# Row maxima from key differences for a quarter of the pairs, and value products in halves of 256 queries

**Profile.** One profiled execution on the slowest core, in us unless ns is written; L12 is line 12 of the kernel. 1 busy time (PEld: TensorE's weight loads), 2 busy tenths in 40 slices (PEclk: granted clock), 3 DMA queues, 4 the chain that ended last, 5 costly groups with the idle time before them and its releaser, 6 DMA issues.

```text
span 1761.1 us, 28293 instructions
## 1 busy us (share of the span) xinstructions
PE 1612.2 (92%) x10680; PEld 476.7 (27%) x10680; DVE 1313.5 (75%) x2618; ACT 987.9 (56%) x1173; POOL 718.7 (41%) x460
## 2 busy tenths in 40 slices
PE   7899999999999999995999499999999999999995
PEld 3232323333332323221444211111111111111122
DVE  5767666666757666742566599999999999999965
ACT  3444555445454545442555307777777777777774
POOL 3577887888787888886233100000000000000012
PEclk8999999999999999997999658999999999999998
DMA  5100000000000000000012520111111211111000
GB/s 114 34 11 13 14 12 9 13 13 8 20 7 14 14 14 13 14 13 17 18 37 59 155 43 10 30 28 30 40 24 24 42 24 24 25 24 24 1 2 24
DMA packets 76217, 46.42 MB, mean 26 GB/s; under 512 B 22158, under 2 KB 74930, under 8 KB 76082
## 3 DMA queue, kind: packets, MB, share of 16 engines
q1 hardware_dynamic: 74738, 43.38, 11.5%
q10 hardware_dynamic: 1344, 1.25, 0.2%
HBM read 25.66 MB, written 9.31 MB: 20 GB/s over the span
## 4 chain that ended last, share of the span: by engine, by line
PE 26%; DVE 18%; ACT 4%; DMA 2%; issue 2%; SPq 1%; POOL 0%; DVEq 0%; ACTq 0%; POOLq 0%
DVE maxpart L1908 16%; PE ps_o L1804 10%; PE ps_r L1766 6%; ACT probs L1725 3%; PE ps_h L1151 3%; PE ps_e L1794 2%; DMA qrows<-maxrow 2%; PE ps_h L1161 1%; PE ps_r L1783 1%; PE ps_g L1246 0%; SPq L1647 0%; DVE prod L1391 0%; PE ps_r L1849 0%; PE ps_u L1172 0%; PE ps_j L1197 0%
## 5 line engine op out<-in xcount | busy, mean ns | idle before, releaser
L1908 DVE TENSOR_REDUCE maxpart<-ps_r 128x1 f32<-128x512 f32 x1024 | 634.5, 682 | 25.6 <-PE ps_r L1766 24.0
L1725 ACT ACTIVATE probs<-ps_e 128x1024 f32<-128x1024 f32 x512 | 504.9, 1023 | 194.3 <-PE ps_e L1794 189.3
L369 POOL TENSOR_TENSOR acc<-acc,probs 128x1024 f32<-128x1024 f32 (+3 forms) x256 | 503.4, 1966 | 76.6 <-ACT probs L422 55.1
L422 ACT ACTIVATE probs<-ps_e 128x1024 f32<-128x1024 f32 (+1 forms) x320 | 285.9, 902 | 369.6 <-PE ps_e L591 123.7
L1766 PE MATMUL ps_r<-krows,qrows 60*128 60x512 bf16 x1024 | 347.1, 402 | 50.0 <-DVE maxpart L1908 17.9
L608 PE MATMUL ps_o<-probs,v 128*64 128x512 f32 (+3 forms) x1280 | 307.7, 560 | 0.2 <-ACT pv_raw L429 0.2
L1690 POOL TENSOR_TENSOR rstd<-veps,power 128x4 f32<-128x4 f32 x8 | 8.1, 1013 | 699.8 <-DVE veps L1958 699.8
L698 DVE TENSOR_REDUCE maxpart<-ps_x 128x2 f32<-128x1024 f32 x192 | 234.5, 1221 | 74.7 <-PE ps_x L516 74.7
L1794 PE MATMUL ps_e<-qrows,krows 62*128 62x512 bf16 x1024 | 279.0, 386 | 3.0 <-DMA qrows<-maxrow 1.3
L1804 PE MATMUL ps_o<-probs,v 128*9 128x512 f32 x2048 | 269.5, 599 | 12.4 <-ACT probs L1725 12.3
L1766 PEld LDWEIGHTS ps_r<-krows,qrows 60*128 60x128 bf16 x1024 | 79.9, 94 | 466.5 <-DVE maxpart L1908 348.3
(11 more groups left out here) (309 smaller groups left out, 1391.7 us busy)
## 6 DMA issues: line engine op xcount, KB each, us to landing
qrows<-q_rows SPq DMA_DIRECT2D x64, 192.0 KB
rbc<-rden SPq DMA_DIRECT2D x128, 64.0 KB, 2.1
q_rows<-parts_q SPq DMA_DIRECT2D x24, 128.0 KB, 2.4
k_rows<-parts_k SPq DMA_DIRECT2D x24, 128.0 KB, 2.4
krows<-k_rows SPq DMA_DIRECT2D x16, 192.0 KB, 5.0
w_rows<-parts_w SPq DMA_DIRECT2D x6, 256.0 KB, 2.3
qrows<-a_rows SPq DMA_DIRECT2D x64, 24.0 KB
qrows<-w_rows SPq DMA_DIRECT2D x64, 24.0 KB
```

Source lines behind the costliest of these rows:

```text
L369: pool.tensor_tensor(acc[:, u % 2, :, o:], acc[:, u % 2, :, o:], probs[:, turn % RING, :, o:], ALU.add)\
L422: act.activation(probs[:, turn % RING, :, o:], ps_e[:, turn % 2, :, o:], ACT.Exp, scale=1.0 / math.sqrt(D0))\
L1725: act.activation(probs[:, HG * (turn % 2) + hh], ps_e[:, e % 2], ACT.Exp).then_inc(s_ex, 1)
L1908: dve.reduce_max(maxpart[:, at:at + 1], ps_r[:, k, :], AX.X).then_inc(s_bf[k], 1)
```

**Timings so far.**

- time, median of 3 runs: 1764.58 us (1761.78 to 1764.82)
- the profiled execution: 1762.89 us, span 1761.1 us
- busy over the span: PE 1612.2, DVE 1313.5, ACT 987.9, POOL 718.7 us
- first block of the maxima at: 1011.2 us
- 1100 to 1200 us: PE 93.27, DVE 95.67, ACT 75.40, POOL 0.00 us busy, granted TensorE clock 1.00
- 1030 to 1050 us (blocks ahead of the turns): PE 20.00, DVE 20.00, ACT 1.56 us busy, granted clock 0.50

**Task.**

```python
q = jnp.einsum(...)   # 16 heads, D = 8, keys and queries of all 2048 tokens
scores = jnp.einsum('bhqd,bhkd->bhqk', q, k) / jnp.sqrt(jnp.float32(D))
scores = scores + G   # G = -(j - P)**2 * 2 / Z**2, a row of it for each head and query
probs = jax.nn.softmax(scores, axis=-1)
ctx = jnp.einsum('bhqk,bhkd->bhqd', probs, v)
```

**Change tried.** Of two score blocks a and b over different keys, the row maximum of both is the maximum of b + relu(a - b). For some pairs TensorE now makes a - b in one matmul over 124 rows: `nrows` holds the keys of the upper rows as they are, those of the lower rows negated, and zeros in the four rows between. ScalarE puts its Relu into `over`; VectorE adds that to block b, still in PSUM, and takes the maximum in one instruction, in place of two reductions. One pair of the four in each turn is done so, and 32 pairs of the 72 blocks ahead of the turns. The order of the blocks in a turn becomes 0, 3, 2, 1, 4, 5, 6, 7, with 0 the difference and 1 the block that joins it. GpSimd and ScalarE prepare `nrows`; small DMAs write zeros.

The value products are issued in halves of 256 queries, four groups of four heads a turn instead of two, each between the two blocks that follow a head's scores. In the first turn after a unit's start they begin one head later.

```diff
+    zrow = l1.enter_context(nc.sbuf_tensor("zrow", [1, 1, KB], BF16))
+    s_z = l1.enter_context(nc.semaphore("s_z"))
...
-            sp.wait_ge(s_cr, 5)
+            sp.wait_ge(s_cr, 6)
+            for row in range(R_M, 64):
+                sp.dma_start(qrows[row:row + 1].rearrange("a u c h (x n) -> a (u c h x) n", n=KB),
+                             zrow[0:1, :, :].to_broadcast([1, 3 * 2 * HG, KB])).then_inc(s_z, 16)
...
+        nrows = sb("nrows", [P, 2, HG, HALF], BF16)
+        over = sb("over", [P, 2, QC], F32)
+        larger = sb("larger", [P, 2, QC], BF16)
...
-            return [("max", b) for b in range(first, min(first + LEAD, NU * BU))]
+            return [("max", first + n) for n in (0, 3, 2, 1, 4, 5, 6, 7) if first < NU * BU]
...
+        DIFF = {b: n for n, b in enumerate([b for b in range(2 * NC, BU + LEAD) if b % 2 == 0] +
+                                           [b for b in range(BU + LEAD, NU * BU) if b % (2 * NC) == 0])}
+        DIFF_OF = {b + 1: n for b, n in DIFF.items()}
+        RING_OF = {op[1]: op[2:] for op in ALL if op[0] == "max"}
+        JOINS = sorted(DIFF_OF)
...
+            def negate_k(g):
+                pool.wait_ge(s_k[g % 2], 16 * NQ * (g // 2 + 1))
+                rows = slice(64, 64 + R_M)
+                pool.tensor_scalar(nrows[rows, g % 2], krows[rows, g % 2], -1.0, None, ALU.mult).then_inc(s_neg, 1)
+                pool.wait_ge(s_neg, g + 1)
+
+            def copy_k(g):
+                pool.wait_ge(s_k[g % 2], 16 * NQ * (g // 2 + 1))
+                pool.tensor_copy(nrows[0:R_M, g % 2], krows[0:R_M, g % 2]).then_inc(s_cpy, 1)
+                pool.wait_ge(s_cpy, g + 1)
+
+            copy_k(0)
...
+            for g in range(1, NG):
+                negate_k(g)
+                copy_k(g)
...
+            def positive(b):
+                n, (k, m) = DIFF[b], RING_OF[b]
+                act.wait_ge(s_bp[k], m + 1)
+                if n >= 2:
+                    k1, m1 = RING_OF[JOINS[n - 2]]
+                    act.wait_ge(s_bf[k1], m1 + 1)
+                act.activation(over[:, n % 2, :], ps_r[:, k, :], ACT.Relu).then_inc(s_bf[k], 1)
...
+            act.wait_ge(s_k[0], 16 * NQ)
+            rows = slice(64, 64 + R_M)
+            act.activation(nrows[rows, 0], krows[rows, 0], ACT.Copy, scale=-1.0).then_inc(s_neg, 1)
+            for n, op in enumerate(BEFORE):
+                if op[0] == "max" and op[1] in DIFF:
+                    positive(op[1])
...
                     exps(HG * turn + hh)
+                    for op in TURNS[turn][2 * hh:2 * hh + 2]:
+                        if op[0] == "max" and op[1] in DIFF:
+                            positive(op[1])
...
+                if b in DIFF:
+                    if b == 2 * NC:
+                        pe.wait_ge(s_z, 16 * 2 * (64 - R_M))
+                    if b == 2 * NC or b % (NQ * BU) == 0:
+                        pe.wait_ge(s_neg, u // NQ + 1)
+                        pe.wait_ge(s_cpy, u // NQ + 1)
+                    return pe.matmul(out, qrows[0:64 + R_M, u % 3, c, hh, t * P:(t + 1) * P],
+                                     nrows[0:64 + R_M, u // NQ % 2, hh, c * KB:(c + 1) * KB], start=True, stop=True)
...
-            def pv(turn, j):
+            def pv(turn, j, first, last):
                 u, at = divmod(turn, TU)
                 pe.wait_ge(s_ex, HG * turn + HG)
                 if at == 0 and j == 0 and u > 0:
                     pe.wait_ge(s_oc, u)
                 for hh in range(HG):
-                    mm = pe.matmul(ps_o[32 * hh:32 * hh + D1 + 1, :], v1[:, TU * j + at, HG * (u // NQ) + hh, :],
-                                   probs[:, HG * (turn % 2) + hh, j, :], start=at == 0 and j == 0,
+                    mm = pe.matmul(ps_o[32 * hh:32 * hh + D1 + 1, first:last], v1[:, TU * j + at, HG * (u // NQ) + hh, :],
+                                   probs[:, HG * (turn % 2) + hh, j, first:last], start=at == 0 and j == 0,
                                    stop=at == TU - 1 and j == 1, skip_group_check=True)
-                mm.then_inc(s_pv, 1)
+                if last == QC:
+                    mm.then_inc(s_pv, 1)
+
+            def pv_part(turn, hh):
+                if turn < 0:
+                    return
+                if turn % TU == 0:
+                    if hh == 1:
+                        pv(turn, 0, 0, QC)
+                    elif hh > 1:
+                        pv(turn, 1, QC // 2 * (hh - 2), QC // 2 * (hh - 1))
+                else:
+                    pv(turn, hh // 2, QC // 2 * (hh % 2), QC // 2 * (hh % 2 + 1))
...
-                rest, late = list(ops), turn % TU == 1
+                rest = list(ops)
                 for hh in range(HG):
                     scores(turn, hh)
                     for op in rest[:1]:
                         ring(op)
-                    if hh % 2 == late and turn > 0:
-                        pv(turn - 1, hh // 2)
+                    pv_part(turn - 1, hh)
...
+                if kind == "max" and i in DIFF:
+                    return
                 dve.wait_ge(s_bp[k], m + 1)
-                if kind == "max":
+                if kind == "max" and i in DIFF_OF:
+                    at, n = i % (2 * BU), DIFF_OF[i]
+                    k1, m1 = RING_OF[i - 1]
+                    dve.wait_ge(s_bf[k1], m1 + 1)
+                    if n >= 2:
+                        k2, m2 = RING_OF[JOINS[n - 2]]
+                        dve.wait_ge(s_bf[k2], m2 + 1)
+                    dve.tensor_tensor_reduce(out=larger[:, n % 2, :], in0=ps_r[:, k, :], in1=over[:, n % 2, :], scale=1.0, scalar=-3e38,
+                                             op0=ALU.add, op1=ALU.max, accum_out=maxpart[:, at:at + 1]).then_inc(s_bf[k], 1)
+                elif kind == "max":
                     at = i % (2 * BU)
                     dve.reduce_max(maxpart[:, at:at + 1], ps_r[:, k, :], AX.X).then_inc(s_bf[k], 1)
```

More of the change, by code:

```diff
@@ L1444, in _ @@
             dve.memset(v1[:, :, :, D1:D1 + 1], 1.0)
+            dve.memset(zrow[0:1, :, :], 0.0).then_inc(s_cr, 1)
             dve.memset(crow[0:1, 3, :], 1.0).then_inc(s_cr, 1)
@@ L1451, in _ @@
             dve.tensor_copy(crow[0:1, 2, :], dj).then_inc(s_cr, 1)
-            dve.wait_ge(s_cr, 4)
+            dve.wait_ge(s_cr, 5)
             dve.tensor_tensor(crow[0:1, 1, :], dj2, crow[0:1, 0, :], ALU.subtract).then_inc(s_cr, 1)
@@ L1561, in build @@
         s_bf = [sem(f"s_bf1{k}") for k in range(3)]
+        s_neg = sem("s_neg1")
+        s_cpy = sem("s_cpy1")
         s_rm = sem("s_rm1")
@@ L1636, in _ @@
         def _(sp):
+            for row in range(R_M, 64):
+                sp.dma_start(nrows[row:row + 1].rearrange("a b h (c n) -> a (b h c) n", n=KB),
+                             zrow[0:1, :, :].to_broadcast([1, 2 * HG * HALF // KB, KB])).then_inc(s_z, 16)
             load_g(sp, 1)
@@ L1679, in _ @@
             pool.tensor_tensor(w_t[:, :], w_t[:, :], w_d[:, :], ALU.add).then_inc(s_wt, 1)
+            pool.wait_ge(s_wt, 1)
+            pool.wait_ge(s_xb, NQ)
+            for g in range(1, NG):
+                negate_k(g)
+                copy_k(g)
             steps = [0]
@@ L1738, in copy_step, with weights_out @@
                                ACT.Copy).then_inc(s_bf[k], 1)
[L1741 to L1744, removed]
+            def positive(b):
[5 more added lines that the diff above has]
+                act.activation(over[:, n % 2, :], ps_r[:, k, :], ACT.Relu).then_inc(s_bf[k], 1)
+            def weights_out(step):
+                if step == 0:
+                    for n, (dst, rows, cols) in enumerate(((w_t, P, DM), (ua_t, UD, P), (lu_t, RANK, UD), (ld_t, DD, RANK))):
+                        act.wait_ge(s_lp, n + 1)
+                        act.activation(dst[:, :], ps_e[0:rows, n // 2, n % 2, 0:cols], ACT.Copy).then_inc(s_lc, 1)
+                    return
+                n = step - 1
+                dst, rows = ((inner, RANK), (outer, UD), (w_d, P))[n]
                 act.wait_ge(s_lp, 5 + n)
                 act.activation(dst[:, :], ps_e[0:rows, n // 2, n % 2, P:2 * P], ACT.Copy).then_inc(s_lc, 1)
+            act.wait_ge(s_k[0], 16 * NQ)
[4 more added lines that the diff above has]
+                    positive(op[1])
+                if n in (8, 16, 24, 32):
+                    weights_out(n // 8 - 1)
             for turn in range(NU * TU):
@@ L1850, in step @@
                 mm.then_inc(s_bp[bank], 1)
-            pe.wait_ge(s_cv, 2)
+            pe.wait_ge(s_cv, 3)
             for n, op in enumerate(BEFORE):
@@ L1876, in _ @@
             for j in range(2):
-                pv(NU * TU - 1, j)
+                pv(NU * TU - 1, j, 0, QC)
             ring(LAST)
@@ L1884, in _ @@
             dve.memset(ps_o[:, :], 0.0).then_inc(s_cv, 1)
+            dve.memset(maxpart[:, :], -3e38).then_inc(s_cv, 1)
             dve.tensor_copy(identb[:, :], ident[:, :]).then_inc(s_cv, 1)
@@ L1977, in normalize @@
                     ins.then_inc(s_no, 1)
+            dve.wait_ge(s_cv, 3)
```

**Predicted.** The prediction took VectorE's reductions to bound the second attention's turns. From 1764.6 us it took 43 us for the turns and 5 us for pairs ahead of them, and added 2 us for preparing `nrows`: 1719 us, range 1700 to 1748 us.

**Effect.** The edit saved 2.5% of the run time.

The changed kernel takes 1718.19 us (median of 4 runs, 1717.2 to 1720.6) against 1763.18 us in the runs beside it: a ratio of 0.975, 95% interval 0.9739 to 0.9762. The predicted time was 1719 us, and the range held it.

A forecast was written before the change was run, and what follows sets the result against it.

The forecast's parts named there:

- VectorE sets the pace of the turns: Second attention, 1100 to 1690 us: VectorE's reductions fill 4.97 us of a 5.33 us turn, 0.621 us a block.
- VectorE falls by 0.47 us a turn: In a turn, one fused add and maximum (0.77 us) replaces two reductions (1.24 us), leaving VectorE 4.50 us plus small work.
- the sum's main term: Turns with blocks: 0.36 us less in each of 119 turns, 43 us in all.
- The halves keep the length but no longer hold back the next block: TensorE's value products, 1.05 us a group: halved, they keep their length but stop delaying the next block a whole microsecond.
- TensorE is waiting for banks for much of a turn: In the turns, set against half-size groups reloading weights twice as often and the 124-row matmul not sharing the array.
- both end close together at 4.6 us: In a turn, ScalarE with the 0.59 us Relu comes to 4.6 us, close to VectorE's 4.50 us plus small work.
- 4.97 us a turn: Predicted length of a turn after the change, 0.36 us less than before.
- a loss in the ring: In the turns, the Relu holds a bank behind an exp; three engines near 4.6 us lose some, giving 4.97 us.
- The small terms: Ahead of the turns: 32 pairs at 1.05 instead of 1.20 us give 5 us; preparing `nrows` is hidden or costs 2 us.
- The strongest way to the other side: Relu after up to two exps shuts its bank 2.6 us; turn grows to 5.5 us, time about 1785 us; slower: 0.08.

**Why the prediction was right in its number and wrong in its cause.**

**The main cause.** Before the change TensorE's in-order sequence, with products of 0.98 to 1.05 us in it, starved VectorE of blocks. In three of the eight turns of a unit, its steady turns, the chain was a closed loop of 5.16 us with two of these products, one exp and only one of the eight reductions in it. Splitting the products so that blocks of the maxima and a head's scores stand between their halves broke that loop, and such a turn fell to 4.78 us: done alone it took the kernel from 1762.4 to 1729.1 us, 33 of the 45 us. The key differences done alone took it from 1762.4 to 1763.5 us, nothing, and left those three turns at 5.16 us. On top of the halves they brought the last 11 us, 1729.1 to 1718.2.

**"VectorE sets the pace of the turns" failed.** It was read from VectorE's share of busy time (95.7% of a window) and from 0.621 us for each block. But a reduction is recorded with 0.68 us and costs 0.598 when the next one follows at once: the busy time hid waits of up to 0.08 us each. VectorE by itself needed 8 x 0.598 = 4.78 us a turn where the turn took 5.34. With the halves alone its visible idle time fell from 0.19 to 0.05 us a turn and its busy time from 4.97 to 4.85 us, with all the reductions still there; together that is nearly all of the 0.27 us by which a turn got shorter. The chain of waits before the change pointed there: from 1100 to 1640 us it was 40.6% VectorE's reductions, 23.6% value products and 12.8% blocks. So VectorE did set the pace in part of each unit, though not in its steady turns.

**"VectorE falls by 0.47 us a turn" was behind the sum's main term, and that term had the wrong owner.** From it came the 0.36 us a turn, 43 us. With the differences alone VectorE's relief turned into waiting, 77 us in 540 instead of 19. The join was also priced too high, at 0.77 us: it costs 0.60 us, as much as a reduction, since the read of its accumulator hides behind the next one.

**"The halves keep the length but no longer hold back the next block" was the mechanism that counted, and it had no term in the sum.** The block reaches VectorE between two holds of 0.55 us. Two other kernels bear it out. With whole products made short by bf16, 0.32 us each, the kernel before took 1725.9 us, as good as with the halves. With the halves side by side and nothing between them it took 1763.1 us, as before. "Keep the length" was off: apart from each other the halves take 2 x 0.55 = 1.10 us instead of 0.98, about 0.24 us of TensorE a turn; side by side they cost nothing.

**"TensorE is waiting for banks for much of a turn" and "both end close together at 4.6 us" failed.** After the change TensorE sets the pace inside a unit: its own serial pieces, 4 x 1.09 + 0.32 = 4.68 us, are the whole chain of a steady turn. With its products in bf16 and nothing taken from the other two the kernel fell to 1667.9 us, and such a turn to 4.20 us with all of ScalarE's exps and the Relu in it. VectorE and ScalarE do end close together, but at 4.20 us and below TensorE: 3.95 + 0.59 us for ScalarE were sums of durations that overlap.

**"4.97 us a turn" came out to the digit, by luck.** Its real parts were 4.68 us from TensorE and about 0.29 us for the ends and starts of units; predicted were VectorE and ScalarE at 4.6 and a loss in the ring, which the chain doesn't show. Over the halves the differences bring 12.5 us between first exp and last block, 0.82 us a unit. In the steady turns the pace goes from VectorE's 4.78 to TensorE's 4.68 us, which gives 0.3 us of that. Most of the rest comes in a unit's last turn, where the next unit waits for VectorE's row maxima: it falls from 6.45 to 5.81 us. The third turn gives some of it back, 5.46 us after 5.22.

**The small terms.** Ahead of the turns 5 us were expected and 2 us given for the preparation. The first reduction began 2.0 us later, as said. An undisturbed pair took 1.08 us, as two starts of joins show:

```profile
1047.26 0.69 DVE L1995 CUSTOM_DVE_ANT_0 larger<-ps_r,over 128x512 bf16<-128x512 f32 x1 [0.38 <-PE ps_r L1834]
...
1048.34 0.69 DVE L1995 CUSTOM_DVE_ANT_0 larger<-ps_r,over 128x512 bf16<-128x512 f32 x1 [0.38 <-PE ps_r L1834]
```

The estimate was 1.05, but the 27 steps between joins from 1019.55 to 1050.49 us took 1.15 us in the mean, with longer ones where TensorE did other small matmuls in between. From the first reduction to the first unit's row maxima it took 37.37 us instead of 39.06, a gain of 1.7 us and not of nearly 5. So the first exp came 1.3 us later and not 3 us earlier: 2.0 us from the late start, 1.7 us back from the pairs, and 1.0 us more between row maxima and first exp. The first blocks started late because the cast of the identity, 0.21 us before, took 2.93 us while GpSimd and ScalarE copied keys into `nrows`, and TensorE waited for it. And ScalarE's table load of 1.28 us, which fell into idle time at 1032.0 us before, now follows the last Relu at 1056.2 us and stands in front of the first exp. In the last unit, without blocks, the halves gave 1.7 us that had no term: it took 45.4 us before and with the differences alone, 43.7 us after and with the halves alone. In spans: 1.3 us at the start, 44.6 us less in the turns with blocks and 1.7 us less in the last unit make 45.0 us less.

**The strongest way to the other side did not come.** A bank shut by the Relu behind two exps: TensorE's weight loads for a block waited 35.3 us for the Relu in 545 us, 0.32 us a turn, and the chain of a steady turn had no ScalarE piece in it. ScalarE also had time to spare: a Relu and four exps took 4.20 us where a turn took 4.97.

The Trainium skill, in "Perfetto Trace Analysis", section "Optimizing Tensor Performance", says that larger matmuls are more efficient than smaller ones when possible. For the product itself the trace agrees where the halves stand apart, 0.98 us whole against 1.10 us in two places, and not where they stand side by side, 0.98 us too; for the kernel the split is worth 33 us, since another engine waited behind the larger one. In "ScalarE: Activation LUTs", section "What ACT_TABLE_LOAD costs", the Trainium skill gives an overlap of about 93 ns for back-to-back activations; with the products in bf16, four exps in a row took 3.83 us, so the three ahead of the last take (3.83 - 1.02) / 3 = 0.94 us each against a recorded 1.02, and the trace agrees.

**What to carry to other kernels.**

Where an in-order engine feeds another through a small ring, price a turn by the closed loop in the chain of waits, piece by piece, and ask of every piece to be removed whether it stands in that loop; a busy share of 95% doesn't put it there. A long instruction on the feeding engine is best cut where the ring can be refilled between the parts: cut and left in one place it brought nothing here. When two changes are made together, run each alone before the gain is given to the one that was meant to bring it.

**What the runs showed of the hardware.**

Durations of queued instructions overlap: a reduction of 128x512 from PSUM is recorded with 0.68 us and costs 0.598 us in a queue (27 in 16.15 us), and an exp of 128x1024 is recorded with 1.02 us and costs 0.94. An add and maximum with an accumulator costs no more than the plain reduction, 0.60 us. Four 32-column products of fp32 over 256 queries take 0.55 us between other matmuls, and two such groups side by side take 0.98 us. A short cast on VectorE took 2.93 us in the three kernels where GpSimd's and ScalarE's copies ran beside it and 0.21 us in the four without them; which of the two copies did it, and how, was not tried. The timeline of the changed kernel:

```profile
1009.42 3.61 ACT L1798 ACTIVATE nrows<-krows 60x4096 bf16<-60x4096 bf16 x1 [7.78 <-PEq L862]
1009.42 3.59 POOL L1700 COPY nrows<-krows 60x4096 bf16<-60x4096 bf16 x1 [23.30 <-POOLq L862]
...
1010.17 2.93 DVE L1965 CAST identb<-ident 128x128 bf16<-128x128 f32 x1
```

With whole products in bf16 TensorE was busy 449.03 of the 500 us from 1100 us, where it had been busy 464.61, and its granted clock was 0.91, a mean of stretches at 2.4 and at 1.2 GHz, where it had been 1.00, 2.4 GHz throughout; 82.7% of the chain from 1100 to 1640 us was VectorE's reductions.
